# ACT normalises the tile read for the mlp, with a scale and an offset made by DVE

**Profiler page.** One profiled execution on the slowest core, in us unless ns is written; L12 is line 12 of the kernel. 1 busy time (PEld: TensorE's weight loads), 2 busy tenths in 40 slices (PEclk: granted clock), 3 DMA queues, 4 the chain that ended last, 5 costly groups with the idle time before them and its releaser, 6 DMA issues. The chain is left out here.

```text
span 2833.5 us, 37949 instructions
## 1 busy us (share of the span) xinstructions
PE 2451.4 (87%) x14016; PEld 1592.4 (56%) x14016; DVE 1481.9 (52%) x2837; ACT 1153.6 (41%) x1820; POOL 1093.1 (39%) x737
## 2 busy tenths in 40 slices
PE   5899977888879999958887799999999982699997
PEld 4666645555534444426665667777777761355553
DVE  2555543343335555529999203444444456477775
ACT  1222214343414444436777303232324232677772
POOL 7647400000016878855444001222212134566651
PEclk9999988999979999987777799999999996799998
DMA  5243323212130121025544501222222129444444
GB/s 208 100 168 113 125 90 126 94 63 93 63 100 28 51 62 55 18 98 196 199 151 138 212 15 45 71 79 74 90 75 89 60 83 260 96 112 112 112 101 115
DMA packets 102536, 293.13 MB, mean 103 GB/s; under 512 B 13761, under 2 KB 55233, under 8 KB 78446
## 3 DMA queue, kind: packets, MB, share of 16 engines
q1 hardware_dynamic: 89134, 237.59, 23.3%
q0 software_dynamic: 13248, 53.48, 8.9%
HBM read 219.38 MB, written 92.64 MB: 110 GB/s over the span
## 5 line engine op out<-in xcount | busy, mean ns | idle before, releaser
L1727 POOL TENSOR_TENSOR e_drive<-e_od,e_coef 128x1536 f32<-128x1536 f32 x16 | 68.4, 4274 | 637.2 <-DVE e_coef L1708 637.2
L2384 DVE TENSOR_TENSOR ef_xs<-e_up_ps,e_silu 128x256 f32<-128x256 f32 x128 | 53.1, 423 | 441.3 <-issue 165.3
L2273 PE MATMUL e_out_ps<-ef_wd_xb,ef_xs 128*128 128x512 f32 x512 | 264.5, 598 | 2.5 <-DVE ef_xs L2384 2.5
L2259 PE MATMUL e_gate_ps<-ef_inv,de_wg 128*128 128x256 f32 x1024 | 246.3, 384 | 17.6 <-DMA ef_inv<-y_t 12.1
L2267 PE MATMUL e_up_ps<-ef_inv,de_wu 128*128 128x256 f32 x1024 | 242.8, 380 | 0.0
L1495 ACT ACTIVATE c_p<-c_s_ps 128x1024 f32<-128x1024 f32 (+1 forms) x160 | 150.1, 938 | 226.0 <-PE c_s_ps L1446 224.0
L2259 PEld LDWEIGHTS e_gate_ps<-ef_inv,de_wg 128*128 128x128 f32 x1024 | 187.1, 192 | 50.2 <-issue 23.1
L2267 PEld LDWEIGHTS e_up_ps<-ef_inv,de_wu 128*128 128x128 f32 x1024 | 195.5, 191 | 26.7
L1382 POOL TENSOR_TENSOR c_total<-c_total,c_p 128x1024 f32<-128x1024 f32 x96 | 200.0, 2083 | 12.8 <-ACT c_p L1495 3.8
L2336 ACT ACTIVATE e_silu<-e_gate_ps 128x256 f32<-128x256 f32 x128 | 46.2, 382 | 340.1 <-PE e_gate_ps L2259 339.8
L376 PE MATMUL a_fw<-a_xt,a_dft 128*128 128x256 f32 x768 | 173.1, 387 | 12.8 <-ACT a_sq L447 12.1
(11 more groups left out here) (264 smaller groups left out, 5200.3 us busy)
## 6 DMA issues: line engine op xcount, KB each, us to landing
a_xf<-in_x_twice SPq DMA_DIRECT2D x16, 1024.0 KB, 6.0
a_xl<-in_x_twice SPq DMA_DIRECT2D x16, 1024.0 KB, 7.8
h<-a_xn SPq DMA_DIRECT2D x16, 1024.0 KB, 10.4
b_x<-h SPq DMA_DIRECT2D x16, 1024.0 KB, 6.9
d_hs<-h SPq DMA_DIRECT2D x16, 1024.0 KB, 7.4
hs<-d_hs SPq DMA_DIRECT2D x16, 1024.0 KB, 4.9
e_hs<-hs SPq DMA_DIRECT2D x16, 1024.0 KB, 4.8
e_res<-h SPq DMA_DIRECT2D x16, 1024.0 KB, 4.8
```

What stands on the lines that cost most here:

```text
L1727: self.nc.gpsimd.tensor_tensor(out, od, coef, ALU.mult).then_inc(self.drive_ready, 1)
L2259: last = nc.tensor.matmul(gate_ps[n % 2][:, 0:N], wg[:, c, m * P:(m + 1) * P], y[:, g % 2, c, :], start=(c == 0), stop=(c == HC - 1))
L2273: nc.tensor.matmul(out_ps[t % GT][:], lhs, wo[:, m, 0:H], start=(m == 0), stop=(m == MC - 1))
```

**Starting point.**

- median of three runs: 2832.0 us
- profiled execution: time, span: 2835.28 us, 2833.5 us
- granted TensorE clock, mean: 0.925
- PE busy: 2451.4 us (87%)
- DVE busy: 1481.9 us (52%)
- ACT busy: 1153.6 us (41%)
- POOL busy: 1093.1 us (39%)
- 1400 to 1440 us: PE, DVE, ACT, POOL busy: 32.99, 38.58, 30.49, 19.10 us

**Computes.**

```python
def rat_read(res, W, gamma, beta, num_outputs):
    b, l, _ = res.shape
    x = res.reshape(b, l, H, C)                      # H = 512, C = 4
    y = jnp.einsum('blhc,hoc->bloh', x, W)           # num_outputs = 2 for the mlp
    mu = y.mean(-1, keepdims=True)
    var = y.var(-1, keepdims=True)
    yn = (y - mu) * jax.lax.rsqrt(var + EPS)
    yn = yn * gamma.reshape(num_outputs, H) + beta.reshape(num_outputs, H)
    return yn.reshape(b, l, num_outputs * H)
...
hidden_states = rat_write(hidden_states, attn_out, attn_wod_w, attn_wab_w, attn_wab_b, attn_du_w, attn_du_b)
mlp_in = rat_read(hidden_states, mlp_read_w, mlp_read_g, mlp_read_b, 2)
```

**Patch.** On DVE `normalise` becomes `invert`, which stands first in the step: it makes `rstd`, and one small operation makes `offset = -mean * rstd`. The normalisation itself, `y * rstd + offset`, is two ACT operations per tile, between ACT's copy of y and its copy of the projection.

```diff
--- before.py
+++ after.py
@@ -1815,6 +1815,7 @@
         var = sb("var", [P, 2, N_OUT])
         std = sb("std", [P, 2, N_OUT])
         rstd = sb("rstd", [P, 2, N_OUT])
+        offset = sb("offset", [P, 2, N_OUT])
         tp = [ps(f"tp{i}", [P, 4, P]) for i in range(TP)]
         rd = [ps(f"rd{i}", [P, 4, N_OUT, FEAT]) for i in range(2)]
         out_ps = ps("out_ps", [P, H])
@@ -1831,6 +1832,7 @@
         projected = sem("d_projected")
         stat_steps, norm_steps = sem("d_stat_steps"), sem("d_norm_steps")
         var_ready, std_ready, yn_ready = sem("d_var_ready"), sem("d_std_ready"), sem("d_yn_ready")
+        rstd_ready = sem("d_rstd_ready")
         hs1_out = [sem(f"d_hs1_out{q}") for q in range(HB)]
         y2_out = [sem(f"d_y2_out{q}") for q in range(2)]
 
@@ -2004,6 +2006,15 @@
                         out = y[:, t % 3].rearrange("p o (b k f) -> p b k o f", b=4, f=FEAT)[:, b]
                         nc.scalar.activation(out, rd[b % 2][:], ACT.Copy).then_inc(rd_emptied, 1)
 
+            def normalise(t):
+                if is_tile(t):
+                    act.wait_ge(rstd_ready, t + 1)
+                    wait(act, tp_filled, y_place[t - 2] + 2 if t >= 2 else 0)
+                    for i in range(N_OUT):
+                        last = nc.scalar.activation(yn[:, t % 2, i, :], y[:, t % 3, i, :], ACT.Identity,
+                                                    bias=offset[:, t % 2, i:i + 1], scale=rstd[:, t % 2, i:i + 1])
+                    last.then_inc(yn_ready, 1)
+
             def root(t):
                 if is_tile(t):
                     act.wait_ge(var_ready, t + 1)
@@ -2012,6 +2023,7 @@
 
             for s in range(STEPS + 1):
                 copy_y(s - 5)
+                normalise(s - 4)
                 if is_tile(s):
                     act.wait_ge(projected, s + 1)
                     w.act_copy_out(act, s, s % 2, out_ps[:])
@@ -2043,18 +2055,16 @@
                     nc.vector.tensor_scalar(var[:, t % 2, :], mv[:, t % 2, :, 1], LN_EPS, None, ALU.add) \
                         .then_inc(var_ready, 1)
 
-            def normalise(t):
+            def invert(t):
+
                 if is_tile(t):
                     dve.wait_ge(std_ready, t + 1)
+                    wait(dve, yn_ready, t - 1)
                     sn.done(nc.vector.reciprocal(rstd[:, t % 2, :], std[:, t % 2, :]))
                     sn.settle()
-                    wait(dve, tp_filled, y_place[t - 2] + 2 if t >= 2 else 0)
-                    for i in range(N_OUT):
-                        ins = nc.vector.tensor_scalar(yn[:, t % 2, i, :], y[:, t % 3, i, :], mv[:, t % 2, i, 0:1],
-                                                      rstd[:, t % 2, i:i + 1], ALU.subtract, ALU.mult)
-                        if i < N_OUT - 1:
-                            sn.done(ins)
-                    ins.then_inc(yn_ready, 1)
+                    nc.vector.scalar_tensor_tensor(out=offset[:, t % 2, :], in0=mv[:, t % 2, :, 0], scalar=-1.0,
+                                                   in1=rstd[:, t % 2, :], op0=ALU.mult, op1=ALU.mult) \
+                        .then_inc(rstd_ready, 1)
 
             def state(t, step):
                 if is_tile(t):
@@ -2062,6 +2072,7 @@
                     w.dve_state_step(dve, t, 0, hs[:, t % HB, :], step)
 
             for s in range(STEPS):
+                invert(s - 4)
                 if is_tile(s - 1):
                     w.dve_log(dve, s - 1, 1)
                     w.dve_plus(dve, s - 1, (s - 1) % 2, 0)
@@ -2070,7 +2081,6 @@
                         dve.wait_ge(w.consts_in, 48)
                     dve.wait_ge(projected, s + 1)
                     w.dve_copy_ab(dve, s, s % 2, ab_ps[:])
-                normalise(s - 4)
                 statistics(s - 3)
                 state(s - 1, 0)
                 if is_tile(s):
```

**Predicted.** The prediction took ACT's loop, some 17.8 us a step, to bound the kernel. It added 7 us for 12 longer steps and 3 us for the tail, less some 4 us: likeliest 2838 us, practically no change, range 2822 to 2852.

**Effect.** New time over old: 1.0060, so slower.

The changed kernel takes 2851.1 us (median of six runs, 2846.6 to 2857.4) against 2836.7 us for the kernel before in runs on the same chips (median of six, 2831.9 to 2840.5): a ratio of 1.0060, 95% interval 1.0047 to 1.0072. It is 14 us slower by the medians, 17 us by the ratio. The two profiled spans are 2850.1 and 2833.5 us, 16.6 us apart.

A forecast was written before the change was run, and what follows sets the result against it.

The forecast's parts named there:

- DVE's relief does not become time: Between attention and mlp, 58.3 us of normalising leave DVE without gain, because ACT's own loop of some 17.8 us bounds the step.
- Root to low copy from 5.15 to 7.0 us: In each step, root, inversion, polynomial to bias addition and transpose stand in one line ahead of ACT's low copy: 1.85 us longer.
- A step longer by 0.6 us, with some 4 us of the total given back: In 12 steps, 1.85 us of longer loop less 1.2 us of slack: 7 us; some 4 us may come back.
- the mean slack: ACT's wait for DVE's spin, 18.3 us in the stage, about 1.2 us a step over 15 steps.
- the given-back term: Some 4 us may come back, as steps whose reads TensorE delivers early have more slack than the mean.
- A slower kernel because the 3.46 us wait for a read comes in every step: TensorE idles longer ahead of reads; 12 steps lose some 2 us more each, about 2862 us; slower by over 0.3%: 0.38.
- The tail, 3 us: At the stage's end ACT must normalise between its copies of y, which adds 3 us.

**Why the prediction was wrong: it saw the longer loop, and took the reads' length the wrong way.**

In the changed kernel a step goes round one loop: ACT's root of the variance, DVE's polynomial and bias addition (which adds a bias to a part of TensorE's projection), TensorE's transpose of eight of its columns, ACT's low copy of them, TensorE's delta product and its read of the state, DVE's spin, ACT's softplus and again the root. The means that follow are of eleven steps of one profiled execution of each kernel.

**Main cause.** The kernel became slower by where the new operations stand, not by how much work they are. The inversion stands at the head of DVE's step, so that DVE's polynomial, and with it the bias addition, waits for ACT's root, and ACT's low copy and TensorE's reads wait for the bias addition. Without any normalisation, moving that one call behind the bias addition took the kernel from 2853.5 to 2824.7 us; in the changed kernel, moving it there and ACT's two operations behind the decay gave 2836.1 us, 0.08% above the kernel before, with the same work on ACT. The inversion at the head is enough by itself: with ACT's operations left out and the inversion still at the head a step took 20.37 us, and with them 19.96 us, or 20.39 in an execution of a kernel that differs from the changed one only in the tail. What stays open is the share of the place of ACT's two operations. They stand ahead of the low copy too, and with them ACT waited there only 0.22 us a step for TensorE's transpose, without them 1.68 us: in the changed kernel ACT's own list from root to low copy was almost as long as the way over DVE. The inversion at the head with ACT's operations behind the decay was not run.

**DVE's relief does not become time: right in the main.** The prediction held that ACT's loop, some 17.8 us, would bound the step. With the normalisation gone from both engines and the inversion behind the bias addition a step took 17.81 us, against 18.97 before. That the two numbers meet so closely is in part luck: root to low copy was longer there than before (5.76 against 5.41 us), and the reads were quicker.

**Root to low copy from 5.15 to 7.0 us: right.** It measured 6.99 us in the step at 1458 us, and on the mean 7.11 against 5.41 us. ACT's two operations (1.55 us, foretold 1.3) just fit into that wait, with 0.22 us left.

**A step longer by 0.6 us, with some 4 us of the total given back: this step failed.** The prediction set the longer way against the mean slack and then took 4 us off, because it expected steps with early reads to gain. The step grew by 0.99 us: 1.70 more from root to low copy, less the 1.42 us of waiting for the spin that vanished, plus 0.71 us for reads and delta products that became longer. So the longer way less the slack, foretold as 7 us in all, came to 11 x 0.28 = 3 us, and the reads, foretold to give back 4 us, cost 11 x 0.71 = 8 us: the given-back term had the wrong sign. In that other execution of the same steps the reads' part was 1.14 us a step.

This term lies in TensorE's clock: the granted clock from 1340 to 1540 us fell from 0.78 to 0.74, a mean between its levels of 1.2 and 2.4 GHz (0.5 and 1.0). In the stage TensorE waited 19.1 instead of 12.1 us for the bias addition and 20.2 instead of 2.9 us for ACT's copies of the state, and more of its reads and delta products ran at the lower level: a matmul of the delta product took 1.09 us on the mean instead of 0.78. Ten extra transposes a step, put where TensorE idled ahead of the reads, raised the granted clock to 0.85, shortened the way from low copy to softplus from 8.22 to 6.70 us, and the kernel took 2833.2 us, 0.02% above the kernel before, with the long way from root to low copy still in it. The sum of the two waits doesn't decide the level alone: without any normalisation and with the inversion behind the bias addition it was 22.1 us, more than the 15.0 us before, at a granted clock of 0.81. What else does stays open.

The Trainium skill's page "TensorE: Matmul & The Clock Gate", section "HAM oscillation — how this bites in real kernels", tells of a kernel that waits ahead of each burst of matmuls and starts every burst at the lower level; the trace here agrees in part, with 0.74 against 0.85 when the waits were filled, though not every burst was slow.

**A slower kernel because the 3.46 us wait for a read comes in every step: the right mechanism, over-sized.** The prediction named it as its rival and priced it at 2 us in each of 12 steps, 2862 us. It was worth 0.71 us a step, 1.14 in the other execution. With half of its price in the likeliest case the sum would have come to 2850 us.

**The tail, 3 us: right in kind, 4.6 us measured.** At the end ACT's normalisation stands in line between its copies of y and TensorE's transposes of the next tile. Without normalisation, and the inversion at the head, the tail was 4.0 us shorter than in the changed kernel.

**The total.** The terms 7 + 3 - 4 made 6 us, called practically no change. In the profiled executions 10.9 us in the steps and 4.6 in the tail made most of 16.6 us; by the medians the kernel is 14 us slower, 2851.1 us, and by the ratio 0.6%. The time lies just inside the upper end of the range, 2852, but that is the range's width: the growth is more than twice the sum.

**What to carry to other kernels.**

When work moves from a full engine to another, follow the small operation that feeds it: where it stands in its engine's list decides which chain waits for whom. One call's place was worth 28.8 us here, more than the 24.7 us that ACT spent on the work moved to it. An engine's slack in such a loop is to be counted before anything is added to the way that it closes. And here TensorE sat in the loop at a granted clock between its levels: longer waits ahead of its matmuls went with longer matmuls behind them, so a longer wait was to be priced twice.

**What the runs showed of the hardware.**

- **Work that nobody needs made the kernel faster.** Ten transposes a step, eight of them taking 1.04 us at 1416.09, raised the granted clock from 0.74 to 0.85 and shortened a step by 1.5 us, from 19.96 to 18.46.
- **Nearly half of the time freed on DVE went to two of its other operations.** Of DVE's three state operations the first now took 2742 ns on the mean and the last 2896 ns, and POOL's addition of the skip term 2926 ns. The groups of the kernel before, 1270 to 1600 us:

```profile
L1770 DVE TENSOR_TENSOR d_hs<-d_hs,d_drive 128x1536 f32<-128x1536 f32 x16 | 31.5, 1972 | 1.7
L1763 DVE TENSOR_TENSOR d_hs<-d_hs,d_drive 128x1536 f32<-128x1536 f32 x16 | 30.9, 1932 | 5.6 <-POOL d_drive L1727 5.5
...
L1740 POOL TENSOR_TENSOR d_hs<-d_hs,d_skip 128x512 f32<-128x512 f32 x16 | 28.5, 1783 | 1.3
```

  These two DVE lines grew by 27.8 us of the 58.3 us that had left DVE. In the changed kernel's timeline the two engines take turns:

```profile
1467.52 1.27 POOL L1733 TENSOR_TENSOR d_skip<-d_plus,d_spin 128x512 f32<-128x512 f32 x1
1467.66 2.74 DVE L1763 TENSOR_TENSOR d_hs<-d_hs,d_drive 128x1536 f32<-128x1536 f32 x1
...
1468.87 2.66 POOL L1737 TENSOR_TENSOR d_skip<-d_skip,d_od 128x512 f32<-128x512 f32 x1
```

  DVE's operation ends 1.61 us after POOL's first one (1470.40 and 1468.79), about the length that it has undisturbed (1.75 us at 1426.63 in the kernel before), and POOL's second one ends 1.13 us after that. The Trainium skill's page "SBUF — State Buffer", section "Who interferes with whom", says that a DVE instruction with two inputs in SBUF and a GpSimd instruction that reads SBUF contend for a port, which one holds as an exclusive lock; the trace agrees, with the 1.61 and 1.13 us.
- **The small offset operation is not always small.** At the head of the step, where POOL rests, its two columns took 0.16 us; behind the bias addition, beside POOL's drive of 4.29 us, they took 2.57 us in the timeline of the changed kernel with the inversion put there. That kernel was still the faster one.

```profile
1453.62 0.15 DVE L2063 RECIPROCAL d_rstd<-d_std 128x2 f32<-128x2 f32 x1
...
1453.80 2.57 DVE L2065 SCALAR_TENSOR_TENSOR d_offset<-d_mv,d_rstd 128x2 f32<-128x2 f32 x1
```
